# Shared units ahead of the second accumulator's adds, and four accumulator blocks summed by TensorE

**Profiler page.** One profiled execution on the slowest core, in us unless ns is written; L12 is line 12 of the kernel. 1 busy time (PEld: TensorE's weight loads), 2 busy tenths in 40 slices (PEclk: granted clock), 3 DMA queues, 4 the chain that ended last, 5 costly groups with the idle time before them and its releaser, 6 DMA issues.

```text
span 349.0 us, 9293 instructions
## 1 busy us (share of the span) xinstructions
PE 331.7 (95%) x3067; PEld 309.6 (89%) x3067; DVE 275.7 (79%) x1137; ACT 205.3 (59%) x449; POOL 239.7 (69%) x243
## 2 busy tenths in 40 slices
PE   8899776989999999999999999999999999999995
PEld 8889676888999999999999999989998989999992
DVE  3899985886767788888888798887878878766585
ACT  3889911737384777566565957464769465664220
POOL 5787632366888778878777878867788777877500
PEclk9999998999999999999999999999999999999999
DMA  7997631499888888888989887969888878873698
GB/s 222 362 383 276 170 75 40 167 286 299 214 176 206 181 205 214 195 204 192 212 179 223 191 207 181 224 152 217 184 214 180 202 178 198 216 153 29 120 378 252
DMA packets 60111, 71.16 MB, mean 204 GB/s; under 512 B 14880, under 2 KB 47904, under 8 KB 60064
## 3 DMA queue, kind: packets, MB, share of 16 engines
q1 hardware_dynamic: 42592, 56.40, 52.0%
q0 software_dynamic: 15360, 13.12, 26.1%
q10 hardware_dynamic: 2112, 1.05, 1.0%
HBM read 54.72 MB, written 15.43 MB: 201 GB/s over the span
## 4 chain that ended last, share of the span: by engine, by line
PE 79%; ACT 10%; DVE 5%; issue 3%; another core or an unknown queue 2%; POOL 0%; ACTq 0%; DVEq 0%
PE bank L1335 28%; PE bank L1345 10%; PE bank L1268 10%; PE bank L1277 5%; PE bank L1354 3%; PE bank L1380 3%; ACT L541 2%; PE bank L1404 2%; PE bank L1395 2%; PE bank L1426 2%; PE bank L1386 2%; PE bank L1420 2%; ACT L544 2%; PE bank L1213 1%
## 5 line engine op out<-in xcount | busy, mean ns | idle before, releaser
L507 POOL DMA_INDIRECT acc<-ys,idx_g x64 | 102.8, 1606 | 30.2 <-issue 18.7
L1335 PE MATMUL bank<-xe,ew 128*128 128x160 f32 x768 | 118.3, 304 | 0.6 <-ACT xe L596 0.4
L1335 PEld LDWEIGHTS bank<-xe,ew 128*128 128x128 f32 x768 | 108.9, 192 | 2.6 <-ACT xe L596 1.3
L488 POOL DMA_INDIRECT gath<-xng,idx_g x80 | 80.3, 1004 | 40.4 <-issue 22.2
L569 ACT ACTIVATE si<-bank 128x480 f32<-128x480 f32 (+1 forms) x96 | 52.0, 542 | 69.6 <-PE bank L1335 33.7
L773 DVE TENSOR_TENSOR ac<-si,bank 128x480 f32<-128x480 f32 x64 | 41.7, 652 | 16.8 <-ACT si L569 11.4
L1345 PE MATMUL bank<-ew,ac 128*128 128x128 f32 x384 | 53.5, 276 | 0.2 <-issue 0.2
L1345 PEld LDWEIGHTS bank<-ew,ac 128*128 128x128 f32 x384 | 49.5, 191 | 1.5 <-issue 0.7
L1268 PE MATMUL bank<-xT,shw 128*128 128x128 f32 x384 | 48.4, 276 | 0.2 <-issue 0.2
L1268 PEld LDWEIGHTS bank<-xT,shw 128*128 128x128 f32 x384 | 46.2, 194 | 0.4 <-issue 0.3
L602 ACT ACTIVATE ys<-bank,gath 128x128 f32<-128x128 f32 x64 | 23.3, 364 | 11.8 <-PE bank L1345 6.9
(11 more groups left out here) (162 smaller groups left out, 582.1 us busy)
## 6 DMA issues: line engine op xcount, KB each, us to landing
ew<-in_expert_w SPq DMA_DIRECT2D x64, 384.0 KB
ew<-in_expert_w SPq DMA_DIRECT2D x64, 192.0 KB
ew<-acc SPq DMA_DIRECT2D x8, 512.0 KB, 7.1
x_sb<-in_x SPq DMA_DIRECT2D x8, 256.0 KB, 6.3
xng<-xn SPq DMA_DIRECT2D x8, 256.0 KB, 4.3
acc<-zeros SPq DMA_DIRECT2D x4, 512.0 KB, 4.7
acc<-betas SPq DMA_DIRECT2D x4, 512.0 KB
gath<-xng,idx_g POOLq DMA_INDIRECT x80
```

What stands on the lines that cost most here:

```text
L488: pool.indirect_dma_start(out=gath[:, p, m, :], out_offset=None, in_=xng, in_offset=bass.IndirectOffsetOnAxis(ap=idx_g[:, g % 4, m:m + 1], ...
L507: pool.indirect_dma_start(out=acc[adds_to[g, m]], out_offset=bass.IndirectOffsetOnAxis(ap=idx, axis=0), in_=src, in_offset=None, compute_o ...
L1335: last = pe.matmul(h_view(n, half_ + 1, CAP)[:, c, :], ew[p][m][:, k * P:(k + 1) * P], xe[:, p, m, :], start=True, stop=True)
```

**Old kernel.**

| what | before |
|---|---|
| time, median of 3 runs (lowest to highest) | 349.2 us (346.35 to 350.71) |
| the profiled execution's own time | 350.79 us |
| span of the profiled execution | 349.0 us |
| granted TensorE clock, mean | 0.994 |
| TensorE matmul busy | 331.7 us (95%) |
| VectorE busy | 275.7 us (79%) |
| ScalarE busy | 205.3 us (59%) |
| chain that ended last: TensorE / ScalarE / VectorE | 79% / 10% / 5% |
| from 331.6 to 340.7 us: TensorE, VectorE busy | 8.26 us, 8.21 us of 9.10 us |
| from 340.7 to 345.1 us: TensorE, VectorE busy | 4.36 us, 3.92 us of 4.40 us |
| from 345.1 to 349.0 us: TensorE, VectorE busy | 0.00 us, 0.69 us of 3.90 us |

**Computes.**

```python
xn = layernorm(x)                          # x: (16, 256, 128), 4096 tokens in 32 tiles of 128
x = x + attention(xn) + ffn(xn)

def ffn(hidden):                           # 64 experts, top 8, capacity 160, width 384
    shared_out = swiglu(hidden, shared_w1, shared_w2)
    ...
    y = where(valid, out_of_expert * weight, 0)
    combined = zeros((T, H)).at[token].add(y)
    return shared_out + combined
```

**Modification.** All of the last shared units' products and adds on VectorE now stand ahead of the adds of the second accumulator. TensorE adds blocks 4, 5, 6 and 7 of both accumulators, in the banks X, A, AQ and AV, where it added blocks 4 and 5 in X and A; VectorE adds blocks 0 to 3 itself. The blocks are stored in the order 0 to 7. In the diff, `NR` is 8, `NT` is 32, `NG` and `B` are 16.

```diff
--- before.py
+++ after.py
@@ -82,8 +82,8 @@
         return end - pools, pools
 
 
-    BY_PE = (4, 5)
-    finals = (0, 1, 2, 3, 6, 7, 4, 5)
+    BY_PE = (4, 5, 6, 7)
+    finals = tuple(range(NR))
 
 
     QUAD = 4
@@ -1152,13 +1152,15 @@
                 dve.wait_ge(sum_done, [k for k in finals if k not in BY_PE].index(r) + 1)
                 dve.tensor_tensor(x_sb[:, tiles(r), :], x_sb[:, tiles(r), :], acc_back(1, r), ALU.add).then_inc(fin_done, 1)
 
+            sums = (X, A, AQ, AV)
+
             def add_sums(k):
 
                 r = BY_PE[k]
                 dve.wait_ge(sums_full, k + 1)
                 dve.wait_ge(res_done, RB * (r + 1))
                 dve.wait_ge(y_done, down_at['s', RB * r + RB - 1] + 1)
-                dve.tensor_tensor(x_sb[:, tiles(r), :], x_sb[:, tiles(r), :], (X, A)[k][:, :].rearrange("p (n d) -> p n d", d=D), ALU.add).then_inc(fin_done, 1)
+                dve.tensor_tensor(x_sb[:, tiles(r), :], x_sb[:, tiles(r), :], sums[k][:, :].rearrange("p (n d) -> p n d", d=D), ALU.add).then_inc(fin_done, 1)
 
             finish(NG - 2)
             for s in range(24, 27):
@@ -1175,22 +1177,13 @@
             add_first(2)
             add_first(3)
             shared_add(28)
-            shared_mul(29)
-            add_first(6)
-            shared_add(29)
-            shared_mul(30)
-            add_second(0)
-            add_second(1)
-            shared_add(30)
-            shared_mul(31)
-            add_second(2)
-            add_second(3)
-            shared_add(31)
-            add_first(7)
-            add_second(6)
-            add_second(7)
-            add_sums(0)
-            add_sums(1)
+            for s in range(29, NT):
+                shared_mul(s)
+                shared_add(s)
+            for r in range(4):
+                add_second(r)
+            for k in range(len(BY_PE)):
+                add_sums(k)
 
         @block.tensor
         def _(pe):
@@ -1519,12 +1512,15 @@
                 shared_down(s - 1)
             shared_down(NT - 1)
 
+            sums = (X, A, AQ, AV)
             pe.wait_ge(x_done, x_at['pair', NG - 1] + 1)
             pe.wait_ge(a_done, a_at['sum', NG - 1] + 1)
+            pe.wait_ge(q_done, q_at['project', B - 1] + 1)
+            pe.wait_ge(v_done, v_at['out T', B - 1] + 1)
             for i in range(2):
                 for k, r in enumerate(BY_PE):
                     pe.wait_ge(acc_in[i][RB * r // NA], 16)
-                    last = pe.matmul((X, A)[k][:, :], ident, acc_back(i, r).rearrange("p n d -> p (n d)"), start=(i == 0), stop=(i == 1))
+                    last = pe.matmul(sums[k][:, :], ident, acc_back(i, r).rearrange("p n d -> p (n d)"), start=(i == 0), stop=(i == 1))
                     if i == 1:
                         last.then_inc(sums_full, 1)
```

**Predicted.** The prediction took TensorE to bound the kernel where the change acts, its added products lengthening the tail. It added +3.4 us to 349.2 us for 352.6 us, with a range of 350.3 to 354.3 us.

**Effect.** Run time went up by 0.86%.

The changed kernel takes 351.26 us (median of 42 runs) against 347.87 us of the kernel before (median of 42 runs): ratio 1.0086, 95% interval 1.0062 to 1.0109. That is 0.0086 x 347.87 = 3.0 us slower. (The medians differ by 3.39 us; they are over all runs, while the ratio leaves disturbed runs out.)

The account below looks back on a forecast made before the run.

Parts of the forecast that it names:

- a product costs 0.86 us: Tail after the last shared unit: eight products instead of four, so the last add starts 3.44 us later, near 348.5.
- the adds taken from between the shared units free nothing: Shared units: these adds fitted between VectorE's waits for TensorE, so the last down product again starts near 340.69.
- VectorE makes up its four second adds: After the shared units: about 0.65 us each, from about 342.1 to 344.7, before the first sum near 346.0.
- the last store takes 3.2 us: End of the kernel: after a last add of 0.7 us, the store takes about 3.2 us, ending at 352.4.
- the argument for the other side: Not slower: TensorE's 0.84 us wait closes, the last store lands 0.5 us sooner, executions fall near the lowest; 348.4 us.
- 349.2 us: Whole kernel: the base time before the change, to which the forecast added 3.4 us.

Follow-up runs that it names:

- three sums: Against the changed kernel, TensorE sums only blocks 4 to 6 and VectorE adds both accumulators of block 7 itself; 349.32 us, ratio 1.0051.

**Why the prediction was right.**

The main cause, shown: TensorE adds blocks of the accumulators only after its last shared unit, so each of the four further products delays the last add of the kernel by its full length. Eight products took 7.03 us where four took 3.60 us, and the last add came 3.43 us later, counted from VectorE's add of the last shared unit but one (8.65 us instead of 5.22 us). With the four sums put on TensorE and VectorE's second adds left between the shared units, that figure was again 8.65 us. With six products it was 6.99 us (there VectorE's own adds lasted as long, to within 0.09 us), and with eight of which one was moved into a wait of TensorE, 7.79 us.

Point by point:

- Forecast: a product costs 0.86 us, so the last add moves by 4 x 0.86 = 3.44 us. Measured: 3.43 us. Right. The Trainium skill ("FP8 and Floating Point Precision", section TensorE Precision Notes) states that a true float32 product takes 4 passes through the array. From this, 2.4 GHz, the higher level of the clock, and the assumption of one column per clock, one gets an estimate of 4 x 512 / 2.4 = 853 ns for a product of 512 columns; the trace agrees, with 0.86 us at a granted clock of 1.00.
- Forecast: the adds taken from between the shared units free nothing, because VectorE only waited for TensorE there. Right. VectorE's busy time in the 9 us ahead of the last down product fell from 8.21 us (in 9.10 us) to 6.29 us (in 9.00 us), and the units still came 2.00 us apart (from 334.44 to 336.44, against 2.01 us, from 337.87 to 339.88, before). TensorE's wait before the last down product stayed at 0.84 us: it hangs on the add of unit 30, which waits for TensorE's own previous down product.
- Forecast: VectorE makes up its four second adds before the first sum is ready, and then waits. Right: they took 2.49 us, and 1.60 us of waiting followed.
- Forecast: the last store takes 3.2 us, as before. This term was mis-sized. From the end of the last add to the end of the span it was 349.0 - 345.79 = 3.21 us before and 348.4 - 345.78 = 2.62 us after, and that is why 3.43 us of delay became 2.84 us at the end (the runs: 3.0 us, where 3.4 us was forecast). The shorter store had been named only in the argument for the other side, as 0.5 us. The term was right for the kernel before by luck: it was taken from the median time from issue to landing of the four stores of ScalarE's queue, while the last of them landed in 2.7 us, and 0.5 us of other time around it made up the 3.2 us.
- The forecast of 352.6 us, with a range of 350.3 to 354.3 us, stood on 349.2 us, the median of three runs. Over 42 runs the kernel before takes 347.87 us; the 1.3 us between the forecast and the measured 351.26 us are mostly this base. The change stays well within 2%, as forecast.

These lines of the waits of the queue of SyncE, the first of the kernel before and the second of the changed kernel (who waited <- for what: us in total, times, longest), show its wait at the end for the last store:

```profile
SPq L92 <- DMA out<-x_sb: 3.2, 1, 3.2
```

```profile
SPq L92 <- DMA out<-x_sb: 2.7, 1, 2.7
```

The stores themselves were faster. These lines give the time from issue to landing of all eight stores, before and after:

```profile
DMA to landing us min/median/max: 2.7/2.8/3.6
```

```profile
DMA to landing us min/median/max: 2.2/2.2/2.7
```

The last store landed 2.7 us after its issue before, and 2.2 us after its issue in the changed kernel, which is 0.5 of the 0.59 us. Why it was faster is argued, not tested: the stores ahead of it were out of its way. The last four adds start within 342.78 to 345.10 before, the first two of them 0.60 us apart, and within 342.52 to 345.09 after, all 0.86 us apart. Here are two stretches of 1 us of the kernel before and then of the changed kernel (window, its length, busy us and records of TensorE, its weight loads, VectorE, ScalarE and GpSimd, then granted clock, DMA share, GB/s):

```profile
344.40:345.40 1.00, 0.66 (x2) 0.00 (x0) 0.83 (x2) 0.00 (x0) 0.00 (x0) 1.00 1.09 330
345.40:346.40 1.00, 0.00 (x0) 0.00 (x0) 0.39 (x1) 0.00 (x0) 0.00 (x0) 1.00 1.15 346
```

```profile
344.40:345.40 1.00, 0.66 (x2) 0.00 (x0) 0.83 (x2) 0.00 (x0) 0.00 (x0) 1.00 1.01 304
345.40:346.40 1.00, 0.00 (x0) 0.00 (x0) 0.38 (x1) 0.00 (x0) 0.00 (x0) 1.00 1.04 314
```

The DMA engines are busy throughout in both, but before they move more bytes, so probably more was still queued ahead of the last store. The other kernels fit. With the last four adds starting within 1.8 us (VectorE's order alone; three sums) the last four stores landed in 2.2, then 2.4, then 2.5 or 2.6, then 2.7 us, each taking longer than the one ahead of it; with 2.6 us (the change; four sums alone; one product moved into the wait) all four landed in 2.2 us. An estimate from these traces agrees: a store of 262,144 bytes every 0.60 us asks for 437 GB/s, and no more than 348 GB/s was moved in such a stretch, while one every 0.86 us asks for 305 GB/s, about what was moved (304 and 314 GB/s). No run changed the spacing of the stores alone. The Trainium skill ("DMA: Bandwidth & Descriptors", section Anatomy of one DMA, for the path of GpSimd) states about 2.0 us fixed and 436 GB/s; from these, 256 KB would take an estimated 2.6 us. These stores go by another path, and the measurements decide: 2.2 us for the last store of the changed kernel, 2.7 us for that of the kernel before.

What the prediction did not see: VectorE's new order has a price of its own. With VectorE's order changed alone and two sums on TensorE, ten adds of 0.60 us one behind the other moved the last add by 2.18 us and the kernel took 351.41 us, ratio 1.0076 (1.003 to 1.0121) to the kernel before. The change does not pay both prices, because VectorE's adds and TensorE's products run side by side and the longer one counts.

**What to carry to other kernels.**

Work that fills an engine's waits was free here, and taking it away gained nothing; work appended behind the last task of the engine that already ends last delays the rest by its full length, so moving adds from a waiting VectorE to the end of a full TensorE is a loss. Weigh a rebalancing by when each engine finishes its last piece, since the parts of a change can each cost and still not add up. Where single executions vary by more than the effect, count in the trace from one event just ahead of the change, not from the span.

**What the runs showed of the hardware.**

The two profiled executions reached the add of the last shared unit but one 339.88 - 336.44 = 3.44 us apart, though the change acts only on the last shared units and behind them, and left their pace as it was. Part of it is very likely TensorE's clock. In the kernel before, the granted clock was 0.57 from 58 to 62 us, near the lower of its two levels (1.2 GHz), after TensorE had stood idle for 2.41 us until 56.63 us. In the changed kernel that wait, for the same copy by ScalarE, was 0.98 us, and the clock stayed at 1.00; the change touches nothing there. These are the windows of the kernel before and of the changed kernel:

```profile
58.00:62.00 4.00, 4.00 (x21) 3.75 (x20) 1.69 (x10) 0.83 (x3) 0.00 (x0) 0.57 0.02 4
```

```profile
58.00:62.00 4.00, 4.00 (x30) 3.58 (x28) 2.83 (x12) 2.26 (x5) 0.00 (x0) 1.00 0.21 77
```

TensorE shows 4.00 us of work in both, but 21 matmul records in the one and 30 in the other. By the clock alone the loss is an estimated 4.00 x 0.43 = 1.7 us, half of the 3.44 us. The starts of the same products bear it out: ahead of the stretch TensorE came out of its wait at 56.63 us before and 56.77 us after, and the first product with weights of 32 columns came at 82.2 us before and 80.8 us after. Where the rest arose was not followed up, and that the longer idle stretch brought the clock down is suggested by the order of events, not shown. The spread of whole executions goes with the clock too: among 25 of the unchanged kernel in one session, the eight with a mean granted clock of 1.00 took 345.12 to 347.53 us, and the four with 0.99 or less 347.14 to 351.62 us.
